# Decoder on eight cores: output projection one round later, cross-attention's offsets and copies rearranged, feed-forward with short lags

## The chip, the cores and the metric

The kernel runs as one program on the eight cores of a Trainium2 chip. Each core has TensorE (PE; its weight loads are listed apart as PEld), VectorE (DVE), ScalarE (ACT), GpSimd (POOL) and SyncE (SP), which works in the order of its own queue and meets the others through semaphores. The time is device microseconds of the slowest core. The cores don't exchange data: the feed-forward layer needs the largest absolute value over all sequences, so every core computes the first two attention layers for all 128 sequences, and from then on mostly its own 16.

## The reference

x is 128 sequences of 64 tokens with 128 channels. There are two decoder layers, each `x + attention(layernorm(x))`, `x + cross_attention(layernorm(x), ctx)`, `x + ffn(layernorm(x))`. The change touches the three parts of the first layer:

```python
# self-attention: 16 query heads of 64, one shared key/value head
sim = einsum('bhid,bjd->bhij', q, k) + bias * sqrt(64)      # causal
out = softmax(sim) @ v ; out.reshape(B, N, 1024) @ Wout + bout
# cross-attention: 16 heads of 8
scores = einsum('bhnd,bhtd->bhnt', q, k) / sqrt(8) + mask
out = (softmax(scores) @ v).reshape(B, N, 128) @ Wo.T + bo
# feed-forward, quantised: scale = sigmoid(clip) * max|x| / 127, over the whole tensor
xq = clip(round(x / scale), -128, 127) * scale
h  = quant(silu(xq @ Wg.T) * (xq @ Wu.T)) ; h @ Wd.T        # width 352
```

The later parts (a narrow self-attention, a wide cross-attention, a linear layer with tanh) are not edited.

## The kernel before

A tile is two sequences, 128 tokens on 128 partitions; `NT` is 64 tiles, `OWN` 8. The residual stream X stays in SBUF. Each stage is a block in which every engine runs its own list of pieces. `skewed(engine, n, [(lag, piece), ...])` writes it out: in round u every piece works on tile t = u - lag, in the order of the list. So the list is the order of the engine's queue, and the lags set how many rounds lie between two steps of a tile. `after(engine, sem, t, back)` waits until the step counted by `sem` is done for tile t - back; the other waits are written as `wait_ge(sem, count)`, where a count of c stands for tiles 0 to c - 1. An engine executes strictly in its queue's order, so a waiting instruction holds all behind it.

*Wide self-attention* (`wide_self_attention`, L531). TensorE's round is scores(u-4), turn(u-2), queries (u-3), attend(u-7), key_value(u-3), queries (u-3), output(u-7). ScalarE's is apply(u-1), exponent(u-5), turned(u-2), queries(u-3), reorder(u-2), outT(u-7), key_value(u-3), queries(u-3). `output` (L661) multiplies the attention result oT, copied out of PSUM by outT (L721), with Wout; its result, the turned tile and the keys and values share one PSUM bank, `misc`. It waits for o_done of its tile, for kv_done and xlo_done of later tiles, since these still read `misc`, and for the residual before.

*Narrow cross-attention* (`narrow_cross_attention`, L1190). TensorE's round is attend(u-8), output(u-9), scores(u-3), turn(u-1), project(u-2), turn_probs(u-6); ScalarE's apply(u-1), apply_ffn(u-11), exponent(u-5), turned(u-1) (L1338), queries_keys(u-2) (L1345, L1347), values(u-2) (four copies at L1355), probsT(u-6); VectorE's, as it shows in the trace, layer-norm statistics, the two offsets (L1404, L1452), normalise(u-8) (reciprocal L1424, product L1427), aggregate_ffn, residual(u-9) (L1432), in every fourth round largest_ffn, softmax(u-3) (L1413, L1418). GpSimd subtracts the maxima, computes the inverse deviations (L1502) and spreads the keys (L1509).

Two PSUM banks are shared. Bank m1 holds the turned tile and attend's results (num, den); bank m2 the queries, keys and values and output's result. So `attend(t)` waits for

```python
pe.wait_ge(xT_done, min(t + 7, NT))      # the turned tiles up to t + 6 are copied out
```

`turn(t)` waits for o_done of t - 7, and `project(t)` last of all for `after(pe, x_done, t, 7)`, the residual of tile t - 7. ScalarE's values (`v_done`), keys and queries are waited for by the next projection.

*Feed-forward* (`ffn`, L1530). 16 groups of 4 tiles. ScalarE scales and rounds (L1764), GpSimd clips and makes integers (L1676, L1682), TensorE transposes them with lag 3 and multiplies with lag 4, ScalarE applies silu (L1777), VectorE forms the hidden values with lag 5 (`hidden`, L1616) and their maximum with lag 6 (L1625). Between these TensorE and ScalarE compute 32 units of keys and values for the second layer's cross-attention. When the maximum is known, the own hidden values are quantised (VectorE `clip`, ScalarE `integers`) and multiplied down.

Of the kernel before, what the change touches and what calls it, by code (L numbers as in the profile page):

```python
# [16 lines left out]
BF16 = mybir.dt.bfloat16  # L17
# [513 lines left out]
def wide_self_attention(k):  # L531
# [8 lines left out]
    with ExitStack() as ctx:  # L540
# [35 lines left out]
        with nc.Block() as block:  # L576
# [8 lines left out]
            def _(pe):  # L585

                def turn(t, ring):
                    after(pe, norm["xn_done"], t)
                    after(pe, xlo_done, t, 1)
                    after(pe, kv_done, t, 2)  # L590
                    after(pe, x_done, t, 6)
                    pe.transpose(xT_psum, norm["xn"][:, t % 2, :], ident).then_inc(norm["xT_psum"], 1)


                def key_value(t, ring):
                    s = t % 2
                    pe.wait_ge(xlo_done, min(t + 2, NT))
                    after(pe, x_done, t, 5)
# [71 lines left out]
                skewed(pe, NT, [(4, scores), (2, turn), (3, queries(0)), (7, attend), (3, key_value), (3, queries(1)), (7, output)], 8)  # L670
# [67 lines left out]
            def _(dve):  # L738
# [99 lines left out]
                skewed(dve, NT, [(7, turn_probs), (0, measure), (0, aggregate), (8, residual), (6, sums), (2, xT_low), (6, invert), (4, bias),  # L838
# [3 lines left out]
            def _(pool):  # L842
# [32 lines left out]
                skewed(pool, NT, [(0, rsqrt), (6, normalise), (7, copy_x), (4, shift), (0, weights_parts)], 8)  # L875
# [314 lines left out]
def narrow_cross_attention(k):  # L1190
# [7 lines left out]
    with ExitStack() as ctx:  # L1198
        sb, ps, sem = allocator(nc, ctx, "ca")
        stats, ff_stats, xn = sb("stats", [P, 2, 6]), sb("ff_stats", [P, 2, 6]), sb("xn", [P, 2, D])  # L1200
        mv, ve, rstd, ff_off = sb("mv", [P, 2, 2, 2]), sb("ve", [P, 2, 2]), sb("rstd", [P, 2, 2]), sb("ff_off", [P, 2])
# [16 lines left out]
        off = sb("off", [P, 2])  # L1218
# [13 lines left out]
        y_psum, x_done, off_done = sem("y_psum"), sem("x"), sem("offset")  # L1232

        with nc.Block() as block:
# [15 lines left out]
            def _(pe):  # L1250
# [9 lines left out]
                def project(t, ring):  # L1260
# [5 lines left out]
                    after(pe, v_done, t, 1, per=4)  # L1266
# [3 lines left out]
                    pe.matmul(m2[:, 2 * P:3 * P], contextT[:, s, :], k["c_wv"][:, :], start=True, stop=True).then_inc(qkv_psum, 1)  # L1270
# [15 lines left out]
                def attend(t, ring):  # L1286
# [3 lines left out]
                    after(pe, v_done, t, per=4)  # L1290
# [28 lines left out]
                def output(t, ring):  # L1319
# [5 lines left out]
                    pe.wait_ge(v_done, 4 * min(t + 7, NT))  # L1325
                    pe.matmul(m2[:, 3 * P:4 * P], oT[:, s, :], k["c_wo"][:, :], start=True, stop=False)
                    pe.matmul(m2[:, 3 * P:4 * P], k["ones"][0:1, :], k["c_row"][0:1, :], start=False, stop=True).then_inc(y_psum, 1)

                skewed(pe, NT, [(8, attend), (9, output), (3, scores), (1, turn), (2, project), (6, turn_probs)], 8)

            @block.scalar
            def _(act):
# [17 lines left out]
                def values(t, ring):  # L1350
                    after(act, zeroed, min(t, 7))
                    after(act, a_psum, t, 8)
                    for r in range(2):
                        for b in range(2):
                            act.activation(vz[r * 64:r * 64 + 64, ring, b, :, :].rearrange("p c (q w) -> p (c q) w", q=2)[:, :, r * HD:r * HD + HD],  # L1355
                                           m2[b * 64:b * 64 + 64, 2 * P:3 * P].rearrange("p (n e d) -> p n e d", e=2, d=HD)[:, :, r, :],
                                           ACT.Copy).then_inc(v_done, 1)
# [15 lines left out]
                def apply(t, ring):  # L1373
# [3 lines left out]
                    act.activation(xn[:, s, :], tile_of(X, t), ACT.Identity, bias=off[:, s:s + 1],  # L1377
# [3 lines left out]
                def apply_ffn(t, ring):  # L1381
                    s = ring % 2
                    after(act, ff_off_done, t)
                    act.activation(tile_of(k["H"], t), tile_of(X, t), ACT.Identity, bias=ff_off[:, s:s + 1],
                                   scale=rstd[:, s, 1:2]).then_inc(ff_normed, 1)

                skewed(act, NT, [(1, apply), (11, apply_ffn), (5, exponent), (1, turned), (2, queries_keys), (2, values), (6, probsT)], 8)

            @block.vector
            def _(dve):  # L1390

                def measure(t, ring):
# [3 lines left out]
                    after(dve, rstd_done, t, 2)  # L1396
                    dve.bn_aggr(mv[:, s, 0, :], stats[:, s, :]).then_inc(mv_done, 1)


                def offset(t, ring):  # L1400
                    s = ring % 2
                    after(dve, rstd_done, t)
                    after(dve, xn_done, t, 2)
                    dve.tensor_scalar(off[:, s:s + 1], mv[:, s, 0, 0:1], rstd[:, s, 0:1], -1.0,  # L1404
                                      ALU.mult, ALU.mult).then_inc(off_done, 1)
# [859 lines left out]
```

## Time and profile before

| | us |
|---|---|
| median of 3 runs (1075.2 to 1076.78) | 1075.91 |
| the profiled execution's own time | 1076.9 |
| its span, first to last instruction, slowest core | 1075.1 |
| spans of the eight cores | 1070.0 to 1075.1 |
| busy: PE, DVE, ACT, POOL | 915.8, 882.0, 769.0, 729.3 |

All cores show nearly the same span and a granted TensorE clock of 0.954 to 0.958. The stages follow each other: setup to some 15 us, wide self-attention, a short preparation at 466 to 473, narrow cross-attention from 474, feed-forward from 806, narrow self-attention of the second layer from 896, wide cross-attention and the last layer to the end. In the timeline a row has the start and the length in us, the engine, the line, the operation and its operands; idle time before it, with what the profile believes ended it, stands in brackets. Several like instructions are merged into one row, x4 for four of them, and the length is then that of all.

### The profile page before, as it was taken

The numbers are of one execution on the slowest core, as the hardware profiler recorded it, in microseconds if no ns is written. First come the engines' busy times: TensorE is split into PE (matmuls) and PEld (weight loads), VectorE is DVE, ScalarE is ACT, GpSimd is POOL, SyncE is SP. The second block draws the span as 40 slices with busy tenths as digits, with TensorE's granted clock in tenths as the row PEclk, the third lists the DMA queues.
The fourth block names the chain that finished last, engine by engine and source line by source line (L and its number), as shares of the span: only waits on it lengthen the run. The fifth ranks groups of instructions, "written<-read, shape, count | busy, mean of one in ns | idle before, by whom it ended". The sixth has DMA issues, their size and how long they took to land. (4 is left out here: it accounts for less than half of the span.)

```text
span 1075.1 us, 43958 instructions; the slowest of 8 cores (1070.0 to 1075.1 us)
## 1 busy us (share of the span) xinstructions
PE 915.8 (85%) x17485; PEld 715.2 (67%) x17489; DVE 882.0 (82%) x1977; ACT 769.0 (72%) x1877; POOL 729.3 (68%) x824
## 2 busy tenths in 40 slices
PE   3799999999999999867999999999977664997885
PEld 3687777777777777745766767676752222885774
DVE  2688898888888898748999999999974998763794
ACT  2566777777776666427989989989858974884673
POOL 2577888888887787629878777777746514893342
PEclk9899999999999999987999999999998996998898
DMA  6610000000000000000101000000000000000000
GB/s 148 171 24 4 2 4 3 4 2 4 3 4 3 4 3 3 2 12 23 25 22 25 22 24 24 22 23 23 23 2 1 1 1 1 2 3 1 3 4 21
DMA packets 38831, 18.68 MB, mean 17 GB/s; under 512 B 16291, under 2 KB 38118, under 8 KB 38630
## 3 DMA queue, kind: packets, MB, share of 16 engines
q1 hardware_dynamic: 38196, 15.79, 6.0%
q8 instruction: 143, 2.34, 1.0%
q14 instruction: 58, 0.48, 0.1%
q10 hardware_dynamic: 434, 0.07, 0.0%
HBM read 15.32 MB, written 0.52 MB: 15 GB/s over the span
## 5 line engine op out<-in xcount | busy, mean ns | idle before, releaser
L860 POOL TENSOR_TENSOR sa_sc<-sa_sc,sa_rs 128x1024 f32<-128x1024 f32 x64 | 121.8, 1903 | 70.0 <-DVE sa_rs L786 70.0
L661 PE MATMUL sa_misc<-w_h,sa_oT 128*128 128x128 f32 x1024 | 129.7, 280 | 32.4 <-ACT sa_oT L721 32.4
L661 PEld LDWEIGHTS sa_misc<-w_h,sa_oT 128*128 128x128 f32 x1024 | 119.2, 191 | 43.0 <-ACT sa_oT L721 43.0
L854 POOL TENSOR_TENSOR sa_sc<-sa_sc,sa_mx 128x1024 f32<-128x1024 f32 x64 | 122.8, 1919 | 14.9 <-DVE sa_mx L775 10.4
L1486 POOL TENSOR_TENSOR ca_sc<-ca_sc,ca_mx 128x1024 f32<-128x1024 f32 x64 | 121.7, 1901 | 7.0 <-DVE ca_mx L1418 7.0
L707 ACT ACTIVATE sa_sc<-sa_sc 128x1024 f32<-128x1024 f32 x64 | 67.7, 1057 | 66.4 <-POOL sa_sc L854 66.4
L618 PE MATMUL sa_qq<-sa_xT,w_a_wq 128*128 128x128 f16 x1536 | 110.2, 223 | 0.1
L618 PEld LDWEIGHTS sa_qq<-sa_xT,w_a_wq 128*128 128x128 f16 x1536 | 98.8, 102 | 1.2 <-issue 0.3
L700 ACT ACTIVATE sa_qT<-sa_qq 128x512 f32<-128x512 f32 x128 | 76.8, 600 | 27.9 <-PE sa_qq L618 27.7
L1509 POOL TENSOR_TENSOR ca_kz<-ca_kT,w_constant 128x512 f32<-128x512 f32 x64 | 66.7, 1043 | 43.5 <-ACT ca_kT L1345 43.1
L1413 DVE TENSOR_TENSOR ca_sc<-ca_ss,ca_mask 128x1024 f32<-128x1024 f32 x64 | 78.0, 1219 | 7.9 <-PE ca_ss L1282 7.4
L760 DVE STREAM_TRANSPOSE sa_pt<-sa_sc 128x1024 f32<-128x1024 f32 x64 | 79.0, 1234 | 4.0 <-POOL sa_sc L860 4.0
L721 ACT ACTIVATE sa_oT<-sa_oo 128x1024 f32<-128x1024 f32 x64 | 65.5, 1024 | 21.1 <-PE sa_oo L648 21.0
L775 DVE TENSOR_REDUCE sa_mx<-sa_sc 128x16 f32<-128x1024 f32 x64 | 78.1, 1221 | 2.2
L1418 DVE TENSOR_REDUCE ca_mx<-ca_sc 128x16 f32<-128x1024 f32 x64 | 78.1, 1220 | 2.2
L636 PE MATMUL sa_ss<-sa_kv,sa_qT 64*64 64x64 f32 x4096 | 76.0, 224 | 3.1 <-ACT sa_qT L700 3.1
L768 DVE SCALAR_TENSOR_TENSOR sa_sc<-sa_ss,w_a_bias 128x512 f32<-128x512 f32 x128 | 78.4, 654 | 0.1
L780 DVE TENSOR_REDUCE sa_sm<-sa_sc 128x16 f32<-128x1024 f32 x64 | 77.3, 1208 | 0.0
L636 PEld LDWEIGHTS sa_ss<-sa_kv,sa_qT 64*64 64x64 f32 x4096 | 67.2, 137 | 11.1 <-issue 3.9
L648 PE MATMUL sa_oo<-sa_pt,sa_kv 32*64 32x256 f32 x2048 | 71.9, 388 | 0.8 <-DVE sa_pt L760 0.8
L1370 ACT ACTIVATE ca_pt<-ca_pp 128x512 f32<-128x512 f32 x128 | 69.4, 594 | 2.8 <-PE ca_pp L1314 1.2
L1314 PE MATMUL ca_pp<-w_constant,ca_sc 128*128 128x128 f32 x512 | 67.3, 275 | 0.0
(310 smaller groups left out, 2474.2 us busy)
## 6 DMA issues: line engine op xcount, KB each, us to landing
ca_contextT<-in_ctx_dram SPq DMA_DIRECT2D x64, 64.0 KB, 2.0
w_x<-in_x_dram SPq DMA_DIRECT2D x7, 512.0 KB, 9.5
ca_mask<-in_mask_BxSxS_ff_dram SPq DMA_DIRECT2D x64, 32.0 KB, 1.8
w_h<-in_L_attn_Wq_dram SPq DMA_DIRECT2D x1, 512.0 KB
w_h<-in_L_attn_Wout_dram SPq DMA_DIRECT2D x1, 512.0 KB
raw_x_wq<-in_L_xattn_Wq_dram SPq DMA_DIRECT2D x1, 512.0 KB
raw_x_wk<-in_L_xattn_Wk_dram SPq DMA_DIRECT2D x1, 512.0 KB
raw_x_wv<-in_L_xattn_Wv_dram SPq DMA_DIRECT2D x1, 512.0 KB
```

The source lines that it names most:

```text
L618: last = pe.matmul(qq[:, c * P:(c + 1) * P], k["a_wq2"][:, a, ch * P:(ch + 1) * P], xT[:, s, b, 0:P], start=n == 0, stop=n == 2)
L636: last = pe.matmul(ss[e][i, ch * S:(ch + 1) * S], qT[r, s, ch, i], kv[r, ring, b, :], start=True, stop=True)
L661: last = pe.matmul(y_psum_at, oT[:, s, c, :], k["a_wo"][:, c, :], start=c == 0, stop=c == 7)
L760: dve.transpose(pt[:, t % 2, :, :, :].rearrange("p e c j -> p (e c j)"), sc[:, t % 4, :, :, :].rearrange("p e c j -> p (e c j)")).then_inc ...
L768: dve.scalar_tensor_tensor(out=sc[:, t % 4, e, :, :], in0=ss[e][:, :].rearrange("p (c j) -> p c j", j=S), scalar=scale, in1=k["a_bias"][:, ...
L775: dve.tensor_reduce(mx[:, t % 2, :], sc[:, t % 4, :, :, :].rearrange("p e c j -> p (e c) j"), AX.X, ALU.max).then_inc(max_done, 1)
L780: dve.tensor_reduce(sm[:, t % 2, :], sc[:, t % 4, :, :, :].rearrange("p e c j -> p (e c) j"), AX.X, ALU.add).then_inc(sum_done, 1)
L854: pool.tensor_tensor(v, v, bcast(mx[:, t % 2, :], 2, S), ALU.subtract).then_inc(shifted, 1)
L860: pool.tensor_tensor(v, v, bcast(rs[:, t % 2, :], 2, S), ALU.mult).then_inc(prob_done, 1)
L1413: dve.tensor_tensor(sc[:, ring % 4, :, :].rearrange("p (a h) j -> p a h j", a=4), ss[:, :, 0:256].rearrange("p a (h j) -> p a h j", j=S), ...
L1418: dve.tensor_reduce(mx[:, s, :], sc[:, ring % 4, :, :], AX.X, ALU.max).then_inc(max_done, 1)
L1486: pool.tensor_tensor(sc[:, ring % 4, :, :], sc[:, ring % 4, :, :], bcast(mx[:, s, :], 2, S), ALU.subtract).then_inc(shifted, 1)
```

## The change

In wide self-attention `output` goes from lag 7 to 8, `residual` from 8 to 9, `copy_x` from 7 to 8, and the counts that go with them are raised by one. ScalarE's list stays.

In narrow cross-attention the two offsets -mean * rstd move from VectorE to GpSimd, behind the power. The value product is issued as four products of 64 columns, which place the even heads on partitions 0 to 63 and the odd ones on 64 to 127, so that two copies of 64x128 replace four of 64x64. `project` stands before `turn` on TensorE, and `turned` behind queries, keys and values on ScalarE. The output's bias row is added by one bf16 product with 96 rows (three parts of the row, times 1/32), in place of an fp32 product with one row; `split_row` prepares the parts once.

In the feed-forward layer GpSimd does all three quantising steps with lag 0, TensorE transposes with lag 1 and multiplies with lag 2, hidden values come with lag 2 and maxima with lag 3. Four key/value units are issued ahead of the groups. The maximum of a group is taken by two reductions, so the memset of the unused rows goes. GpSimd quantises two of the six hidden pieces at the end. Two one-column activations load the tables of Silu and Exp early.

```diff
--- wide_self_attention: waits of turn, key_value, output; lists of PE, DVE, POOL
-                    after(pe, x_done, t, 6)
+                    after(pe, x_done, t, 7)
...
-                    pe.wait_ge(kv_done, min(t + 5, NT))
-                    pe.wait_ge(xlo_done, min(t + 6, NT))
+                    pe.wait_ge(kv_done, min(t + 6, NT))
+                    pe.wait_ge(xlo_done, min(t + 7, NT))
...
-                skewed(pe, NT, [(4, scores), (2, turn), (3, queries(0)), (7, attend), (3, key_value), (3, queries(1)), (7, output)], 8)
+                skewed(pe, NT, [(4, scores), (2, turn), (3, queries(0)), (7, attend), (3, key_value), (3, queries(1)), (8, output)], 8)
...
--- narrow_cross_attention, TensorE
-                    pe.matmul(m2[:, 2 * P:3 * P], contextT[:, s, :], k["c_wv"][:, :], start=True, stop=True).then_inc(qkv_psum, 1)
+                    for b in range(2):
+                        for r in range(2):
+                            at = 2 * P + b * 64
+                            last = pe.matmul(m2[r * 64:r * 64 + 64, at:at + 64].rearrange("p (n d) -> p n d", d=HD), contextT[:, s, b * 64:b * 64 + 64],
+                                             k["c_wv"][:, :].rearrange("p (n e d) -> p e n d", e=2, d=HD)[:, r, :, :], start=True, stop=True)
+                    last.then_inc(qkv_psum, 1)
...
-                    pe.matmul(m2[:, 3 * P:4 * P], k["ones"][0:1, :], k["c_row"][0:1, :], start=False, stop=True).then_inc(y_psum, 1)
+                    pe.matmul(m2[:, 3 * P:4 * P], row_ones[:, :], row_parts[:, :], start=False, stop=True).then_inc(y_psum, 1)
...
-                skewed(pe, NT, [(8, attend), (9, output), (3, scores), (1, turn), (2, project), (6, turn_probs)], 8)
+                skewed(pe, NT, [(8, attend), (9, output), (3, scores), (2, project), (1, turn), (6, turn_probs)], 8)
--- ScalarE
                     for r in range(2):
-                        for b in range(2):
-                            act.activation(vz[r * 64:r * 64 + 64, ring, b, :, :] ...
+                        rows = slice(r * 64, r * 64 + 64)
+                        act.activation(vz[rows, ring, :, :, :] ... m2[rows, 2 * P:3 * P] ...
...
-                skewed(act, NT, [(1, apply), (11, apply_ffn), (5, exponent), (1, turned), (2, queries_keys), (2, values), (6, probsT)], 8)
+                skewed(act, NT, [(1, apply), (11, apply_ffn), (5, exponent), (2, queries_keys), (2, values), (1, turned), (6, probsT)], 8)
--- VectorE loses offset and offset_ffn, GpSimd's rsqrt(step) gains
+                    after(pool, rstd_done, step)
+                    if step < NT:
+                        pool.tensor_scalar(off[:, s, 0:1], mv[:, s, 0, 0:1], rstd[:, s, 0:1], -1.0, ALU.mult, ALU.mult).then_inc(off_done, 1)
+                    if step >= FF_LAG:
+                        pool.tensor_scalar(off[:, s, 1:2], mv[:, s, 1, 0:1], rstd[:, s, 1:2], -1.0, ALU.mult, ALU.mult).then_inc(ff_off_done, 1)
--- ffn
-                skewed(dve, NG, [(5, hidden(0)), (5, hidden(1)), (5, hidden(2)), (6, largest)], 4)
+                skewed(dve, NG, [(2, hidden(0)), (2, hidden(1)), (2, hidden(2)), (3, largest)], 4)
...
-                    pool.tensor_scalar(xq[:, s, :], xr[:, s, :], MAGIC, None, ALU.subtract).then_inc(q_done, 1)
+                    pool.tensor_scalar(xq[:, s, :], xr[:, s, :], -MAGIC, 1.0, ALU.add, ALU.mult).then_inc(q_done, 1)
...
-                skewed(pool, NG, [(1, clipped), (1, integers)], 4)
+                skewed(pool, NG, [(0, rounded), (0, clipped), (0, integers)], 4)
...
-                skewed(pe, NG, [(3, turn), (4, products(0)), (0, keys_values), (4, products(1)), (4, products(2))], 4)
+                for unit in range(EARLY):
+                    key_value_unit(unit)
+                skewed(pe, NG, [(2, products(0)), (2, products(1)), (1, turn), (2, products(2)), (2, keys_values)], 4)
...
-                skewed(act, NG, [(0, scaled), (3, turned), (0, keys_values), (4, silu)], 4)
+                skewed(act, NG, [(1, turned), (2, silu), (2, keys_values)], 4)
```

## Rows read from the trace of the kernel before

**Rows 1.** the lines view, 100 to 400 us: shapes xcount | busy us, mean ns | idle, releaser

```profile
L661 PE MATMUL sa_misc<-w_h,sa_oT 128*128 128x128 f32 x720 | 91.1, 280 | 20.5 <-ACT sa_oT L721 20.5
```

**Rows 2.** the timeline of a self-attention round: start us, us, engine, line [idle before]

```profile
302.00 1.02 ACT L721 ACTIVATE sa_oT<-sa_oo 128x1024 f32<-128x1024 f32 x1 [0.18 <-PE sa_oo L648]
302.92 0.38 ACT L692 ACTIVATE sa_kv<-sa_misc 128x256 f32<-128x256 f32 x1
303.40 2.02 PE L661 MATMUL sa_misc<-w_h,sa_oT 128*128 128x128 f32 x16 [0.45 <-ACT sa_oT L721]
```

**Rows 3.** busy us (instructions) by stretch: PE, PEld, DVE, ACT, POOL, then clock, DMA, GB/s

```profile
600.00:700.00 100.00, 92.91 (x1688) 68.47 (x1673) 97.62 (x231) 89.55 (x246) 77.81 (x83) 1.00 0.09 23
```

**Rows 4.** the timeline of VectorE in cross-attention: tile 1, one round, tile 57

```profile
507.71 0.96 DVE L1424 RECIPROCAL ca_rden<-ca_m 128x128 f32<-128x128 f32 x1 [0.33 <-PE ca_m L1303]
...
604.08 0.20 DVE L1404 TENSOR_SCALAR ca_off<-ca_mv,ca_rstd 128x1 f32<-128x1 f32 x1
604.19 0.20 DVE L1452 TENSOR_SCALAR ca_ff_off<-ca_mv,ca_rstd 128x1 f32<-128x1 f32 x1
604.31 0.95 DVE L1424 RECIPROCAL ca_rden<-ca_m 128x128 f32<-128x128 f32 x1
605.29 0.29 DVE L1427 TENSOR_TENSOR ca_oT<-ca_m,ca_rden 128x128 f32<-128x128 f32 x1
...
605.59 0.26 DVE L1432 TENSOR_TENSOR w_x<-ca_m,w_x 128x128 f32<-128x128 f32 x1
...
779.32 0.96 DVE L1424 RECIPROCAL ca_rden<-ca_m 128x128 f32<-128x128 f32 x1 [0.39 <-PE ca_m L1303]
```

**Rows 5.** the timeline of VectorE in feed-forward, first hidden and last maximum

```profile
823.43 2.06 DVE L1616 SCALAR_TENSOR_TENSOR ff_hidden<-ff_u,ff_sup,w_x 128x512 f32<-128x512 f32 x3 [14.14 <-ACT w_x L1777]
...
886.16 0.17 DVE L1660 TENSOR_REDUCE ff_top<-ff_amax 128x1 f32<-128x16 f32 x1
```

**Rows 6.** the timeline of TensorE at the end of self-attention

```profile
463.07 2.05 PE L661 MATMUL sa_misc<-w_h,sa_oT 128*128 128x128 f32 x16 [1.23 <-ACT sa_oT L721]
```

**Rows 7.** the timeline of TensorE in the same cross-attention round

```profile
603.11 0.65 PE L1299 MATMUL ca_m<-ca_pt,ca_vz 128*32 128x64 f32 x32
...
605.73 0.30 PE L1257 MATMUL ca_m<-w_constant,ca_xn 128*128 128x128 f32 x1
606.07 0.46 PE L1268 MATMUL ca_m<-ca_xT,w_c_wq 128*128 128x128 f32 x2
...
606.59 0.39 PE L1270 MATMUL ca_m<-w_c_wv,ca_contextT 128*128 128x128 f32 x2
606.81 1.04 PE L1314 MATMUL ca_pp<-w_constant,ca_sc 128*128 128x128 f32 x8
607.78 0.65 PE L1299 MATMUL ca_m<-ca_pt,ca_vz 128*32 128x64 f32 x32
```

**Rows 8.** the timeline of ScalarE in the same round

```profile
606.51 0.27 ACT L1338 ACTIVATE ca_xT<-ca_m 128x128 f32<-128x128 f32 x1
607.01 0.37 ACT L1345 ACTIVATE ca_kT<-ca_m,w_c_bk 128x128 f32<-128x128 f32 x1 [0.23 <-PE ca_m L1270]
607.28 0.36 ACT L1347 ACTIVATE ca_qT<-ca_m,w_c_bq 128x128 f32<-128x128 f32 x1
607.53 0.94 ACT L1355 ACTIVATE ca_vz<-ca_m 64x64 f32<-64x64 f32 x4
```

**Rows 9.** the lines view of feed-forward, 802 to 896 us

```profile
L1682 POOL TENSOR_SCALAR ff_whole_numbers<-ff_xr 128x512 bf16<-128x512 f32 x16 | 23.8, 1490 | 1.3
L1777 ACT ACTIVATE w_x<-ff_g,ff_sgate 128x512 f32<-128x512 f32 x32 | 20.5, 685 | 4.3 <-PE ff_g L1712 4.3
L1676 POOL TENSOR_SCALAR ff_xr<-ff_xr 128x512 f32<-128x512 f32 x16 | 9.8, 614 | 21.9 <-ACT ff_xr L1764 21.8
```

**Rows 10.** the timeline of feed-forward, table load and first key/value units

```profile
821.30 1.28 ACT L1777 ACT_TABLE_LOAD   x1
806.96 2.78 PE L1727 MATMUL ff_kv<-w_x_wv,w_cT 128*64 128x512 f16 x12
```

More of the change, by code:

```diff
@@ L597, in key_value @@
                     pe.wait_ge(xlo_done, min(t + 2, NT))
-                    after(pe, x_done, t, 5)
+                    after(pe, x_done, t, 6)
                     for n, (a, b) in enumerate(PARTS):
@@ L836, in value_biases @@
                         dve.tensor_tensor(prep["xbvB"][:, :, :], bcast(k["ones"][:, :], 1, 8), bcast(prep["xbv"][:, :], 2, P), ALU.mult)
-                skewed(dve, NT, [(7, turn_probs), (0, measure), (0, aggregate), (8, residual), (6, sums), (2, xT_low), (6, invert), (4, bias),
+                skewed(dve, NT, [(7, turn_probs), (0, measure), (0, aggregate), (9, residual), (6, sums), (2, xT_low), (6, invert), (4, bias),
                                  (4, row_max), (2, spread_bias), (0, ffn_weights), (0, value_biases)], 8)
@@ L873, in weights_parts @@
                         pool.tensor_tensor(low, whole, high, ALU.subtract)
[L875 removed]
+                skewed(pool, NT, [(0, rsqrt), (6, normalise), (8, copy_x), (4, shift), (0, weights_parts)], 8)
 def wide_cross_attention(k):
@@ L1265, in project @@
                     after(pe, k_done, t, 1)
-                    after(pe, v_done, t, 1, per=4)
+                    after(pe, v_done, t, 1, per=2)
                     after(pe, x_done, t, 7)
@@ L1289, in attend @@
                         pe.wait_ge(one, 4)
-                    after(pe, v_done, t, per=4)
+                    after(pe, v_done, t, per=2)
                     after(pe, p_done, t, per=2)
@@ L1376, in apply @@
                     after(act, xT_psum, t, 2)
-                    act.activation(xn[:, s, :], tile_of(X, t), ACT.Identity, bias=off[:, s:s + 1],
+                    act.activation(xn[:, s, :], tile_of(X, t), ACT.Identity, bias=off[:, s, 0:1],
                                    scale=rstd[:, s, 0:1]).then_inc(xn_done, 1)
@@ L1395, in measure @@
                     after(dve, stats_done, t)
-                    after(dve, rstd_done, t, 2)
+                    after(dve, off_done, t, 2)
                     dve.bn_aggr(mv[:, s, 0, :], stats[:, s, :]).then_inc(mv_done, 1)
[L1400 to L1405, printed above, removed]
                 def softmax(t, ring):
@@ L1588, in units_of @@
         def units_of(g):
-            return 2 if g < 3 else 3 if g == 3 else 1
-        first_unit = [sum(units_of(f) for f in range(g)) for g in range(NG + 1)]
+            return 2 if g in (3, 6, 9, 12) else 1
+        EARLY = 4
+        BY_POOL = ((1, 1), (1, 2))
+        first_unit = [EARLY + sum(units_of(f) for f in range(g)) for g in range(NG + 1)]
         last_units = range(min(first_unit[NG], UNITS), UNITS)
@@ L1671, in _, with rounded @@
             def _(pool):
+                def rounded(g, s):
+                    after(pool, q_done, g, 4)
+                    pool.tensor_scalar(xr[:, s, :], group_of(H, g), sinv[:, 0:1], MAGIC, ALU.mult, ALU.add).then_inc(r1, 1)
                 def clipped(g, s):
@@ L1742, in down @@
                 def down(g, s):
-                    after(pe, dq_done, g, per=3)
+                    pe.wait_ge(dq_done, 3 if g == 0 else 3 * OG - len(BY_POOL))
+                    if g > 0:
+                        pe.wait_ge(late_done, len(BY_POOL))
                     for n in range(GROUP):
@@ L1760, in _ @@
             def _(act):
-                def scaled(g, s):
-                    after(act, q_done, g, 4)
-                    act.activation(xr[:, s, :], group_of(H, g), ACT.Copy, bias=MAGIC, scale=sinv[:, 0:1]).then_inc(r1, 1)
                 def turned(g, s):
@@ L1802, in _ @@
                 act.activation(identb[:, :], ident, ACT.Copy).then_inc(e_done, 1)
+                act.activation(spare[:, :], k["f_clip"][:, 0:1], ACT.Silu)
+                for unit in range(EARLY):
+                    key_value_unit(unit)
                 act.wait_ge(scales[0], 5)
-                skewed(act, NG, [(0, scaled), (3, turned), (0, keys_values), (4, silu)], 4)
+                skewed(act, NG, [(1, turned), (2, silu), (2, keys_values)], 4)
+                act.activation(spare[:, :], k["f_clip"][:, 0:1], ACT.Exp)
                 for unit in last_units:
```

72 lines of the change are left out of this document (51 added, 21 removed).

## The prediction, made before the change was run

> **What bounds the kernel now.** I read the page's slices first, to see the stages follow each other, then the busy times by stretch, the grouped lines, and last the timeline of single rounds: the change touches waits, and only single rounds show those. The stages it touches run from about 20 to 465 us (wide self-attention), 474 to 805 (narrow cross-attention) and 806 to 896 (feed-forward).
>
> In self-attention the reader should see a round of 300/45 = 6.67 us (720 output matmuls, 16 a round) with one TensorE stall each, 20.5/45 = 0.46 us, which the view puts down to the copy oT (L721) [rows 1]. The single round says otherwise: the oT copy ends at 303.02, the key/value copy L692 behind it on ScalarE at 303.30, and the output matmul starts at 303.40 [rows 2]. In all 45 rounds I looked at it started 0.09 to 0.10 us after L692 (once 0.29), and 0.37 after L721. What ends the stall is `output`'s other wait, for kv_done.
>
> In cross-attention VectorE is 97.6% busy, TensorE 93%, at full clock [rows 3]. From the reciprocal of tile 1 (507.71) to that of tile 57 (779.32) are 56 rounds: 271.6/56 = 4.85 us [rows 4]. Call the start of a round's reciprocal R.
>
> In feed-forward VectorE idles 14.14 us until the first `hidden`, then runs 16 groups from 823.43 to 886.16, 3.9 us each [rows 5].
>
> **Self-attention, part by part.** `output`, `residual` and `copy_x` each go one round later, and output's kv_done wait rises from t+5 to t+6 tiles. With t one smaller, that is the same tile's key/value copy, of the same round. ScalarE's order is not edited: outT(u-7) still stands ahead of key_value(u-3). So output(u-8) no longer needs this round's oT, but still needs a copy queued behind it, and starts 0.10 us after L692 as before. The steady round stays 6.67 us: 0 us. If I misread which wait is last, the 0.37 us between the two ends is the most a round gives, some 57 x 0.37 = 21 us. At the ends: one early round lacks an output (0 to -2 us, an output being 2.02 us [rows 2]); in the drain, where keys are long done, the stall of 1.23 us before the last output [rows 6] goes, but another output then stands ahead of it (+0.8 us, 2.02 less 1.23). I take -1 us in all, between -2 and +1.
>
> **Cross-attention.** What is lighter: the two offsets leave VectorE. They start 0.11 us apart and free 604.31 - 604.08 = 0.23 us a round, not 0.40 [rows 4], since instructions overlap. GpSimd takes them on, between the pow and `blocks`. It is 78% busy [rows 3], so 1.07 us of a round are free for two products that take VectorE 0.2 each [rows 4]; I take 0, and only beyond that twofold and more would it bind. The bias row as one bf16 matmul lightens TensorE, outside the loop below; ScalarE loses two of four value copies. The one-time split of the row (8 small VectorE operations of the residual's size, 0.26 [rows 4], some 2 us) falls where VectorE waits for the first scores: 0, at most +2. VectorE alone would then allow 4.85 - 0.23 = 4.62 us.
>
> What is new is a loop. TensorE now does project(u-2) before turn(u-1), and ScalarE keys, queries and values before `turned`. But `attend` keeps its wait for xT_done of tile t+6: the turn of the round just before, since its result shares PSUM bank m1 with the turned tile. Before, `turned` came ahead of the projection's copies and was long done. Now attend must wait for the whole of: residual, projection, keys copy, queries copy, two value copies, turned. And the residual waits for attend's reciprocal. Its length:
>
> R to the end of the residual: 605.85 - 604.31 = 1.54 us [rows 4]. To the projection's start: 0.15, as from the end of oT (605.58) to the turn (605.73) [rows 4, 7]; before, it was 0.22 behind the residual, the turn between. Projection to its result: before 606.98 - 606.07 = 0.91; the value product in four 64-column pieces, two beside each other, streams as many columns' worth, and changes the array's tile shape. I take 1.00; ends 0.90 and 1.25 (no overlap of the pieces, four times about 0.11 in place of 0.22 [rows 7], and a tenth or so for the change). To the keys copy 0.03, keys to queries 0.27, queries to values 0.25 [rows 7, 8]. Two value copies of 64x128: the four of 64x64 took 0.94, 0.24 apart; a 128x128 copy takes 0.27 [rows 8]. I take 0.27 each, 0.54; ends 0.48 and 0.60. Turned 0.27, and 0.10 from ScalarE to TensorE as in [rows 2]. Attend's start to the next reciprocal: 604.31 - 603.11 = 1.20 [rows 4, 7].
>
> Sum: 1.54 + 0.15 + 1.00 + 0.03 + 0.27 + 0.25 + 0.54 + 0.27 + 0.10 + 1.20 = 5.35 us. Ends: 5.19 (0.90, copies 0.48) and 5.73 (the projection after 0.22, 1.25, copies 0.60). This is above what VectorE wants even in every fourth round, where largest_ffn adds a 512-column pass of at most 0.69 [rows 9] (4.62 + 3/4 x 0.69 = 5.14), so every round takes it, and VectorE's and ScalarE's savings turn to idle time. 56 x (5.35 - 4.85) = +28 us; ends +19 and +49. Without the wait for turned, TensorE would start attend after turn_probs: 1.54 + 0.15 + 1.00 + 0.25 (ends 0.12 and 0.34) for a turn no longer hidden in the wait for the residual + 0.97 for turn_probs [rows 7] = R + 3.9, against R + 4.15 with the wait. The drain's nine rounds gain about 0.1 us each: -1.
>
> The array-shape term is where a rule speaks. Before, projection, turn_probs and turn all are 128x128; the gap from the last transposes (0.97 for eight) to the 32-column attend doesn't show a drain by itself [rows 7]. The Trainium skill (TensorEngine Tiling (Array Packing), Key Properties) says that changing the tiling mode drains TensorE; each round would then pay two drains more, around the value product. By it the projection term is nearer its upper end; without any drain it is 0.90 and the round 5.25. ScalarE is the other place: the 64x64 copies start 0.24 us apart [rows 8]. The skill (ScalarE: Activation LUTs, What ACT_TABLE_LOAD costs) gives an ACTIVATE without pointer operands 186 ns + 0.833 ns per element, 93 ns overlapped; its estimate for 128 elements is 0.20 us each and the round 5.21. Both leave the sign.
>
> **Feed-forward.** The lags fall from 3, 4, 5 to 1, 2, 2 rounds; rounding moves from ScalarE to GpSimd. VectorE remains the bound of the 16 groups: the reduction in two parts adds at most one issue of about 0.1 us a group (+0 to 1.6 us). GpSimd's three passes are 2.1 us at 0.61 each, or 3.9 if rounding and the final subtraction take the 1.49 of L1682 [rows 9], still no more than VectorE's round. The gain is the start. Before, the first hidden began at 823.43. After, four key/value units come first, at 2.78/2 us each from 806.96, to about 812.4 [rows 10]; then six steps, each at most a 512-column pass of 0.69 with its handover in it (transposes, copy, products, the next group's transposes and copy, which precede silu, and silu) [rows 9], some 3.7 us: 816.1. The table load of 1.28 us [rows 10] is over by then. The second group waits for one more such pass, some 1 us, and the groups some 0.4 us in all for the split. So 7.3 - 1.4 = -6 us; ends -3 (GpSimd slow in all passes) and -8. The two quantised pieces given to GpSimd change little, as the end waits for ScalarE's last key copies, which move with the rest: 0. The Exp table loaded early may give narrow self-attention 0 to 1.3 us; I take 0.5.
>
> **Sum.** Own time 1076.9 us, the span of 1075.1 and 1.8 around it, 1.0 over the median 1075.91. Self-attention -1, cross-attention +28 - 1, feed-forward -6, table -0.5: +19.5, and 1075.9 + 19.5 = 1095 us.
>
> **Rivals.** *Faster: the xT wait is met in time.* If the reordered copies came early enough, VectorE or TensorE would bound at 4.62 to 4.70 us; 56 x -0.2 = -11, with the rest -20: 1056 us. For it: VectorE 97.6% busy and 0.23 taken off. Against: ScalarE executes in order, and its keys copy starts only 0.03 us after the projection's result [rows 7, 8], so nothing can run ahead; it decides if turned ends before R + 3.4 (4.62 less 1.20). 10%. *TensorE alone*: the residual wait and the turn bind, the copies don't: 4.88 us (0.90 for the projection, 0.12 for the turn) to 5.1, in the middle 5.0: 56 x 0.15 = +8, then -8.5: 1076 us, no change. Against: with the same projection the copies outlast turn and turn_probs by 0.2 us [rows 7, 8]. 5%. *Self-attention gives its whole stall as well*: 1095 - 21 = 1074 us; the 45 equal distances to L692 speak against it, 3%. *Dearer: pieces of the value product one after another, or TensorE's clock falling with its idle time* (it was 1.00 here [rows 3]): 5.73 us, +21, 1116 us. 4%.
>
> **How the numbers follow.** The forecast has 78%: 1095 us, its own range 1080 to 1110. That range leaves out the 1056, the cases near 1075 and the dear one, together with a little of its own tails about 2 in 10, so it stands. A difference under 0.2% (2.2 us) can't be told from none. Faster: 10 + 3 + 3 (of the case around 1076) = 16%; same 2%, the rest of that case; slower 82%.
>
> **What would show it.** In cross-attention: rounds of 5.3 to 5.4 us without the long fourth one; TensorE idle before attend's first matmul, released by the ScalarE copy `turned`; turned directly behind the value copies; VectorE down from 97.6% to about 81% (4.73 less 0.40 busy, of 5.35). In self-attention: rounds still 6.67 us, output 0.1 us behind the key/value copy. In feed-forward: first hidden some 7 us earlier, then 3.9 us a group. A cross-attention round under 4.85 us makes the prediction wrong, as does a self-attention round under 6.5.

## The result, and the profile after

The changed kernel takes 1115.42 us (median), the kernel before 1076.35 us in the same rounds: ratio 1.0369, 95% interval 1.0354 to 1.0383. It is slower, as forecast, but by 39 us where 19 were predicted, and outside the range of 1080 to 1110. In some executions the cores of one die show a lower granted clock and take longer: the medians here are of all executions, which shifts them by at most 1.3 us, and the ratios and rows are of executions and cores without it. The profiled execution of the changed kernel took 1114.8 us, its span was 1113.0 on the slowest core (1108.2 to 1113.0 on the eight).

First the lines view of wide self-attention, 100 to 400 us (instructions | busy us, mean ns | idle before), the answer to [rows 1]:

```profile
L661 PE MATMUL sa_misc<-w_h,sa_oT 128*128 128x128 f32 x720 | 91.0, 280 | 20.3 <-ACT sa_oT L721 20.3
```

Then 100 us of cross-attention by stretch, with the columns of [rows 3]:

```profile
600.00:700.00 100.00, 78.43 (x1578) 57.26 (x1575) 81.35 (x167) 71.86 (x180) 76.73 (x107) 1.00 0.08 20
```

Self-attention did not move. In cross-attention TensorE, VectorE and ScalarE all fell by 14 to 18 points at full clock: no engine is the bound, a chain through several is. The timeline shows it, with a self-attention round ahead (as [rows 2]) and feed-forward behind (as [rows 5]):

```profile
300.38 1.02 ACT L721 ACTIVATE sa_oT<-sa_oo 128x1024 f32<-128x1024 f32 x1 [0.19 <-PE sa_oo L648]
301.30 0.38 ACT L692 ACTIVATE sa_kv<-sa_misc 128x256 f32<-128x256 f32 x1
301.78 2.02 PE L661 MATMUL sa_misc<-w_h,sa_oT 128*128 128x128 f32 x16 [0.45 <-ACT sa_oT L721]
...
507.78 0.96 DVE L1425 RECIPROCAL ca_rden<-ca_m 128x128 f32<-128x128 f32 x1 [0.62 <-PE ca_m L1311]
...
602.56 0.96 DVE L1425 RECIPROCAL ca_rden<-ca_m 128x128 f32<-128x128 f32 x1 [1.05 <-PE ca_m L1311]
...
603.85 0.26 DVE L1433 TENSOR_TENSOR w_x<-ca_m,w_x 128x128 f32<-128x128 f32 x1
604.26 0.46 PE L1271 MATMUL ca_m<-ca_xT,w_c_wq 128*128 128x128 f32 x2 [0.66 <-DVE w_x L1433]
...
604.87 0.45 PE L1276 MATMUL ca_m<-w_c_wv,ca_contextT 128*64 128x64 f32 x8
605.37 0.37 ACT L1355 ACTIVATE ca_kT<-ca_m,w_c_bk 128x128 f32<-128x128 f32 x1 [1.52 <-PE ca_m L1276]
605.63 0.36 ACT L1357 ACTIVATE ca_qT<-ca_m,w_c_bq 128x128 f32<-128x128 f32 x1
605.88 0.56 ACT L1365 ACTIVATE ca_vz<-ca_m 64x128 f32<-64x128 f32 x2
606.47 0.28 ACT L1348 ACTIVATE ca_xT<-ca_m 128x128 f32<-128x128 f32 x1
606.99 0.65 PE L1307 MATMUL ca_m<-ca_pt,ca_vz 128*32 128x64 f32 x32 [0.54 <-ACT ca_xT L1348]
608.14 0.96 DVE L1425 RECIPROCAL ca_rden<-ca_m 128x128 f32<-128x128 f32 x1 [1.05 <-PE ca_m L1311]
...
820.64 0.96 DVE L1425 RECIPROCAL ca_rden<-ca_m 128x128 f32<-128x128 f32 x1 [1.45 <-PE ca_m L1311]
...
857.05 2.06 DVE L1633 SCALAR_TENSOR_TENSOR ff_hidden<-ff_u,ff_sup,w_x 128x512 f32<-128x512 f32 x3 [7.82 <-ACT w_x L1815]
860.93 2.06 DVE L1633 SCALAR_TENSOR_TENSOR ff_hidden<-ff_u,ff_sup,w_x 128x512 f32<-128x512 f32 x3 [1.81 <-ACT w_x L1815]
...
868.77 2.06 DVE L1633 SCALAR_TENSOR_TENSOR ff_hidden<-ff_u,ff_sup,w_x 128x512 f32<-128x512 f32 x3
...
873.35 2.06 DVE L1633 SCALAR_TENSOR_TENSOR ff_hidden<-ff_u,ff_sup,w_x 128x512 f32<-128x512 f32 x3 [0.79 <-ACT w_x L1815]
...
923.32 0.18 DVE L1680 TENSOR_REDUCE ff_top<-ff_amax 128x1 f32<-128x32 f32 x1
...
925.35 0.80 DVE L1653 TENSOR_SCALAR w_h<-w_h 128x512 f32<-128x512 f32 x1
```

From one reciprocal (602.56) to the next (608.14) each step begins where the one before ends: residual, projection, keys, queries, values, turned (L1348), attend (L1307), reciprocal. Both engines at the ends wait for it, TensorE 0.54 and VectorE 1.05 us. The 56 rounds from tile 1 to tile 57 take 820.64 - 507.78 = 312.86 us, 5.59 each, against 4.85 [rows 4].

The span grew by 37.9 us. By place (after less before): self-attention to its last residual -0.9; from there to tile 1's reciprocal +1.0; the 56 rounds +41.25; cross-attention's drain (to the reciprocal of the last tile) -0.15; from there to the first hidden -7.5; the sixteen groups +3.5 (62.73 to 66.27 us); the last maximum to narrow self-attention's first statistics +0.8; the rest -0.1.

### The profile page after: what moved, and what is told of

Its sections match the earlier page's. It is cut to its first block and busy times, and to the rows that moved or that the text cites. A ratio compares the mean times of both kernels' runs of the same rounds, so it can differ in the third digit from the quotient of the medians.

```text
span 1113.0 us, 44370 instructions; the slowest of 8 cores (1108.2 to 1113.0 us)
## 1 busy us (share of the span) xinstructions
PE 900.4 (81%) x17804; PEld 706.0 (63%) x17809; DVE 870.4 (78%) x1869; ACT 735.0 (66%) x1733; POOL 760.9 (68%) x973
## 5 line engine op out<-in xcount | busy, mean ns | idle before, releaser
L860 POOL TENSOR_TENSOR sa_sc<-sa_sc,sa_rs 128x1024 f32<-128x1024 f32 x64 | 121.8, 1903 | 67.9 <-DVE sa_rs L786 67.9
L1425 DVE RECIPROCAL ca_rden<-ca_m 128x128 f32<-128x128 f32 x64 | 61.3, 958 | 57.1 <-PE ca_m L1311 57.1
L1355 ACT ACTIVATE ca_kT<-ca_m,w_c_bk 128x128 f32<-128x128 f32 x64 | 23.6, 368 | 101.0 <-PE ca_m L1276 101.0
L721 ACT ACTIVATE sa_oT<-sa_oo 128x1024 f32<-128x1024 f32 x64 | 65.6, 1025 | 20.8 <-PE sa_oo L648 20.8
```

The costliest lines, as they stand in the source:

```text
L860: pool.tensor_tensor(v, v, bcast(rs[:, t % 2, :], 2, S), ALU.mult).then_inc(prob_done, 1)
```

## The experiments

Each ratio is against the kernel before on the same chip, with its 95% interval. "A round" is, in cross-attention, the mean of the 56 rounds between the reciprocals of tiles 1 and 57, on the slowest core of the profiled execution.

### The order in cross-attention

**One list back: ScalarE.**

```diff
-skewed(act, NT, [..., (5, exponent), (2, queries_keys), (2, values), (1, turned), (6, probsT)], 8)
+skewed(act, NT, [..., (5, exponent), (1, turned), (2, queries_keys), (2, values), (6, probsT)], 8)
```

> The changed kernel with one list put back: on ScalarE `turned` stands ahead of the projection's copies again, TensorE's list stays changed. Theory (a loop through ScalarE's order: attend waits for turned, turned for four copies, these for the projection, that for the residual): the copies leave the loop, and it closes on TensorE instead. From the changed kernel's round at 602.56: residual's end 1.55, projection 0.15 later, its value part 0.61 in, 0.38 to the turn, 0.17 to turn_probs, 0.97 to attend, 1.15 to the next reciprocal = 4.98 us a round; 56 x (4.98 - 5.58) = -33 us, about 1082 us. Rival (the value product in four 64-column pieces is what costs, whatever the order on ScalarE): the round stays 5.4 to 5.6 us, 1105 to 1115 us.

Measured: 1083.59 us, ratio 1.0074 (1.0049 to 1.0099); a round 4.985. TensorE's timeline, one round:

```profile
600.32 0.46 PE L1271 MATMUL ca_m<-ca_xT,w_c_wq 128*128 128x128 f32 x2 [0.67 <-DVE w_x L1433]
...
601.48 1.04 PE L1322 MATMUL ca_pp<-w_constant,ca_sc 128*128 128x128 f32 x8
602.44 0.65 PE L1307 MATMUL ca_m<-ca_pt,ca_vz 128*32 128x64 f32 x32
```

TensorE waits for the residual before the projection and no longer before attend, which follows the last transposes at once. The copies are out of the loop, and TensorE closes it, at the length worked out.

**The other list back: TensorE.**

```diff
-skewed(pe, NT, [..., (3, scores), (2, project), (1, turn), (6, turn_probs)], 8)
+skewed(pe, NT, [..., (3, scores), (1, turn), (2, project), (6, turn_probs)], 8)
```

> The changed kernel with the other list put back: on TensorE the turn stands ahead of project again, ScalarE's list stays changed. Theory (ScalarE's order closes the loop): turned still waits behind keys, queries and values, so the round stays 5.58 us, at most 0.07 more for the turn between residual and projection: 1115 us, within 4. Rival (TensorE's order is what lengthened the round): it falls towards 4.9 us, near 1078 us.

Measured: 1122.37 us, ratio 1.0442 (1.0426 to 1.0457); a round 5.70, 0.11 longer, where at most 0.07 were allowed for. Putting TensorE's order back gains nothing while ScalarE's stays as changed; it costs, since the projection stands behind the turn (0.34 from the turn's start to the projection's).

**Both lists back.** Both edits above.

> The changed kernel with both cross-attention lists put back; everything else of the change stays. Theory: no loop over turned is left. TensorE's chain is that of the kernel before plus 0.16 us for the pieces of the value product: 3.47 + 0.16 from reciprocal to attend, and 1.15 to 1.20 on: 4.8 us, VectorE alone 4.8 in the mean over four rounds; together 4.80 to 4.90 a round. 56 x (4.85 - 5.58) = -41 us: 1074 us (1070 to 1078). Rival (something else in the change slows cross-attention: GpSimd's two offset products, or the array shape of the value product): the round stays over 5.1 us, over 1088 us.

Measured: 1080.42 us, ratio 1.0052 (1.0037 to 1.0067); a round 4.97, between theory and rival (the range of the theory ended at 1078). The loop over `turned` is gone, yet the kernel is still slower than before. The timeline of TensorE, one round:

```profile
605.40 0.30 PE L1260 MATMUL ca_m<-w_constant,ca_xn 128*128 128x128 f32 x1 [0.48 <-DVE ca_oT L1428]
...
607.76 0.65 PE L1307 MATMUL ca_m<-ca_pt,ca_vz 128*32 128x64 f32 x32
```

From the turn to attend there is no pause but 2.36 us of work, against 2.05 in the kernel before (605.73 to 607.78 in [rows 7]). The value product in pieces was the suspect.

**The two lists alone, on the kernel before.** The same swap as in the change, with the whole value product, four copies, and the offsets on VectorE.

> The kernel before with the two cross-attention lists swapped as in the change, and nothing else: value product whole, four value copies, offsets on VectorE. Theory: the same loop with four copies in it: 1.54 to the residual's end, 0.15, 0.91 to the projection's result, 0.03, 0.27, 0.25, 0.94 for four copies, 0.27 for turned, 0.24 from ScalarE to attend, 1.20 to the next reciprocal = 5.80 us a round; 56 x (5.80 - 4.85) = +53 us, about 1129 us, dearer than the whole change. Rival (the order costs little, the new pieces cost): 4.9 to 5.1 us, 1079 to 1090 us.

Measured: 1128.28 us, ratio 1.0495 (1.0479 to 1.0510); a round 5.806. The order of the two lists alone costs 53 us, more than the whole change; with this order in place the rest of the cross-attention change makes the round shorter: 5.806 against 5.587. In its round the four copies took 0.97 us to the start of turned (0.59 for two in the changed kernel), and the keys copy began 0.94 us behind the projection (1.11 with the pieces): -0.38 and +0.17 make the 0.21 between them, which leaves nothing for the offsets' move.

### Two terms of the loop

**The value product whole, with both lists back.**

```diff
-for b in range(2):
-    for r in range(2):
-        last = pe.matmul(m2[r * 64:r * 64 + 64, at:at + 64]..., contextT[:, s, b * 64:b * 64 + 64], ...)
-last.then_inc(qkv_psum, 1)
+pe.matmul(m2[:, 2 * P:3 * P], contextT[:, s, :], k["c_wv"][:, :], start=True, stop=True).then_inc(qkv_psum, 1)
```

and four copies of 64x64 in `values`, so the edit changes the product and the copies together.

> The changed kernel with both cross-attention lists put back, and the value product whole again with its four value copies; offsets stay on GpSimd, the bias row stays one bf16 product. With both lists back the round was 4.96 to 5.0 us, 0.15 over what I had expected, TensorE going from the turn to attend without a pause. Theory (the pieces cost TensorE time: 0.61 instead of 0.52 before the value product, 0.39 instead of 0.22 behind it, 1.02 instead of 0.97 for turn_probs, 0.31 us a round): the round falls to 4.67 to 4.8 us, 56 x -0.25 = -14 us to 1066 us (1063 to 1070). Rival (the rest lies in the handovers over GpSimd's offsets or in VectorE's order): it stays at 4.95 us, 1080 us.

Measured: 1065.68 us, ratio 0.9907 (0.9894 to 0.9920); a round 4.73. TensorE's timeline:

```profile
602.52 0.30 PE L1260 MATMUL ca_m<-w_constant,ca_xn 128*128 128x128 f32 x1 [0.40 <-DVE ca_oT L1424]
602.86 0.46 PE L1271 MATMUL ca_m<-ca_xT,w_c_wq 128*128 128x128 f32 x2
603.16 0.39 PE L1272 MATMUL ca_m<-ca_contextT,w_c_wk 128*128 128x128 f32 x2
603.38 0.39 PE L1273 MATMUL ca_m<-w_c_wv,ca_contextT 128*128 128x128 f32 x2
603.60 1.04 PE L1317 MATMUL ca_pp<-w_constant,ca_sc 128*128 128x128 f32 x8
604.57 0.65 PE L1302 MATMUL ca_m<-ca_pt,ca_vz 128*32 128x64 f32 x32
```

The reader should compare starts, not durations: key product to value product 0.22 us here, 0.32 in pieces (604.55 to 604.87 in the changed kernel); value product to the next 0.22 against 0.38; turn to attend 2.05 again against 2.36. So the pieces cost TensorE 0.3 us a round. The four copies don't hold attend here, as TensorE goes to it from the transposes without idle time. By the Trainium skill (TensorEngine Tiling (Array Packing), Key Properties) a change of the tiling mode drains TensorE; the trace agrees in sign, 0.1 us ahead of the pieces and 0.16 behind them, though it can't part a drain from the pieces' own time. What is left of the change here (offsets on GpSimd, the bias row as one bf16 product) pays once TensorE is out of the way: 4.73 against 4.85; the two weren't tried apart.

**The counter's increment.** In the changed kernel, `attend`:

```diff
+gate(k, pe)
 after(pe, v_done, t, per=2)
 after(pe, p_done, t, per=2)
 after(pe, o_done, t, 1)
 pe.wait_ge(xT_done, min(t + 7, NT))
-gate(k, pe)
```

> The changed kernel with one line moved: in cross-attention's attend the increment of the counter that nothing waits for (gate) stands ahead of the four waits instead of between the last wait and the first matmul. Theory (that instruction sits in the loop: ScalarE's turned to attend took 0.24 us, where copies elsewhere reach TensorE in 0.10): the round falls by 0.14 us, 56 x 0.14 = -8 us, 1107 us. Rival (0.24 is what a start of the 32-column attend after a wait takes, with or without it): 1115 us.

Measured: 1108.32 us, ratio 1.0299 (1.0279 to 1.0320); a round 5.468, 0.12 shorter. The timeline of ScalarE and TensorE:

```profile
604.32 0.28 ACT L1348 ACTIVATE ca_xT<-ca_m 128x128 f32<-128x128 f32 x1
...
604.74 0.65 PE L1307 MATMUL ca_m<-ca_pt,ca_vz 128*32 128x64 f32 x32 [0.43 <-ACT ca_xT L1348]
```

From the end of turned (604.60) to attend 0.14 us, against 606.99 - 606.75 = 0.24 in the changed kernel. One instruction that does nothing for the result, between the wait and the matmul, cost 7 us.

### Wide self-attention

**The part of the change alone, on the kernel before.**

> The kernel before with the wide self-attention part of the change alone (output, residual and copy_x one round later, ScalarE's list as it was). Theory: the output product still waits for the key/value copy queued behind oT, the round stays 6.66 us, and only the ends move: -0.9 us by the changed kernel's trace, 1074.5 us (ratio 0.999). Rival (the later output frees its stall): -21 us, 1054 us.

Measured: 1075.12 us, ratio 1.0001 (0.9991 to 1.0010): no change that can be measured, and no sign of 21 us.

**ScalarE's list alone, on the kernel before.**

```diff
-skewed(act, NT, [..., (2, reorder), (7, outT), (3, key_value), (3, queries(1)), ...], 8)
+skewed(act, NT, [..., (2, reorder), (3, key_value), (7, outT), (3, queries(1)), ...], 8)
```

> The kernel before with only ScalarE's list of wide self-attention changed (key_value ahead of outT), output not moved. Theory: the output product then needs this round's oT, which is queued behind the key/value copy: it starts 0.9 us later than the second query product's end (1.02 us of the oT copy behind the key/value copy), against 0.45 before; the round grows by some 0.4 us, 57 x 0.4 = +23 us, 1098 us (1085 to 1105). With output moved as well the same list gave 28 us: neither edit pays alone. Rival (the list alone is what pays): 1048 us.

Measured: 1092.66 us, ratio 1.0164 (1.0147 to 1.0181), 18 us slower, inside the range and under the 23 worked out; a round 6.96 instead of 6.67. The lines view, 100 to 400 us:

```profile
L661 PE MATMUL sa_misc<-w_h,sa_oT 128*128 128x128 f32 x688 | 88.2, 281 | 30.9 <-ACT sa_oT L721 30.9
```

Here the stall of 30.9/43 = 0.72 us is truly that of oT: in all 43 rounds the output product starts 0.05 us after L721 ends, and 0.96 to 0.97 after L692.

**Both together: the same list in the changed kernel.**

> The changed kernel with ScalarE's list of wide self-attention changed: key_value stands ahead of outT. Theory (what ends TensorE's stall before the output product is the key/value copy, queued behind the oT copy that this round's output no longer needs): the output then starts right behind the second query product, 0.4 us earlier a round; the round falls from 6.66 to 6.2 to 6.3 us, 57 x 0.4 = -23 us: 1092 us (1089 to 1097). Rival 1 (the stall is ended by something else): 6.66, 1115 us. Rival 2 (another engine takes over at once: ScalarE's second query copy comes 0.35 later): 6.5 to 6.6 us, 1106 to 1112 us.

Measured: 1087.07 us, ratio 1.0099 (1.0082 to 1.0115), 28 us under the changed kernel; more than expected. A round fell from 6.67 to 6.18 in the mean of 40. The lines view, same stretch:

```profile
L661 PE MATMUL sa_misc<-w_h,sa_oT 128*128 128x128 f32 x777 | 98.4, 280 | 0.0
```

and the timeline:

```profile
289.11 0.83 PE L618 MATMUL sa_qq<-sa_xT,w_a_wq 128*128 128x128 f16 x12
289.31 0.39 ACT L692 ACTIVATE sa_kv<-sa_misc 128x256 f32<-128x256 f32 x1 [0.50 <-PE sa_misc L604]
289.60 1.02 ACT L721 ACTIVATE sa_oT<-sa_oo 128x1024 f32<-128x1024 f32 x1
289.80 2.02 PE L661 MATMUL sa_misc<-w_h,sa_oT 128*128 128x128 f32 x16
```

The output still starts 0.10 us behind the end of L692 (289.70), but this now comes while the query product is streaming: the stall is 0.0 and TensorE is 99.6% busy from 200 to 300 us. The later output was a precondition that was made and never used.

### Feed-forward

**Its part alone, on the kernel before.**

> The kernel before with the feed-forward part of the change alone. By the traces of before and after its part is -7.5 to the first hidden, +3.5 in the sixteen groups, +0.8 between the last maximum and the first statistics of narrow self-attention, 0 behind: -3.2 us, 1072.9 us (ratio 0.997). Rival (in the changed kernel the stage came out cheaper or dearer for what stood ahead of it): -6 or 0.

Measured: 1072.88 us, ratio 0.9968 (0.9957 to 0.9980): the part gives 3 us, alone as in the whole. On four of its cores, the slowest among them, the sixteen groups took 67.8 to 67.9 us, on the other four 66.3; more on this difference in the last section.

**One key/value unit in every group.**

```diff
-            return 2 if g in (3, 6, 9, 12) else 1
+            return 1
```

> The changed kernel with one key/value unit in every feed-forward group (the four groups with two give one up); the four units left over go behind the groups, ahead of the turn that the second scale needs. Theory (in groups 3, 6, 9 and 12 ScalarE copies two units, silu comes late, and VectorE waits 0.79 us): every group takes 3.92 us, the time from first hidden to the last maximum falls from 66.3 to 63.7 us; the four units behind cost 0.6 to 1.6 of it, so 1114 us for the whole, between -2.6 and 0 of the changed kernel. Rival (the longer groups come from GpSimd's three passes or the split reduction): 66.3 us as before.

Measured: 1115.18 us, ratio 1.0369 (1.0353 to 1.0386), the time unchanged. On cores 1, 5 and 7 the sixteen groups took 64.35 to 64.36 us, against 66.26 to 66.28 in the changed kernel, and the three waits of 0.79 us are gone: 1.9 us. What follows, to the first statistics of narrow self-attention, grew by 0.7 to 1.3 us on them, for the four units moved there. The theory on the groups holds, at 1.9 rather than 2.6 (three groups waited, not four); it buys almost nothing.

**No pieces on GpSimd.**

```diff
-        BY_POOL = ((1, 1), (1, 2))
+        BY_POOL = ()
```

> The changed kernel without the two quantised pieces on GpSimd: VectorE and ScalarE do all six again. Theory (VectorE's passes were slowed by GpSimd's, 0.80 to 0.91 instead of 0.48 and 0.71 instead of 0.43, so the two pieces taken from it saved nothing): with them back each pass takes 0.43 to 0.48, and the time from the second maximum to narrow self-attention's first statistics falls from 11.3 to some 10.6 us. Rival (the passes are slow for another reason, 0.8 each): it grows by 1.5 to 3 us. On the whole time at most 1 us either way, 1115 us; the trace decides, not the time.

Measured: 1115.68 us, ratio 1.0368 (1.0350 to 1.0387). The timeline of VectorE on core 5 (granted clock 0.960 over the run, as in the changed kernel's):

```profile
922.85 0.18 DVE L1680 TENSOR_REDUCE ff_top<-ff_amax 128x1 f32<-128x32 f32 x1
...
924.87 0.43 DVE L1653 TENSOR_SCALAR w_h<-w_h 128x512 f32<-128x512 f32 x1
925.21 0.48 DVE L1651 TENSOR_SCALAR w_h<-ff_hidden,ff_sinv 128x512 f32<-128x512 f32 x1
...
933.96 0.29 DVE L2030 BATCH_NORM_STATS2 na_stats<-w_x 128x6 f32<-128x128 f32 x1 [0.76 <-PEq L170]
```

With GpSimd silent the second pass takes 0.43 where the changed kernel's took 0.80 (L1653 at 925.35). On core 5 of the changed kernel it took 0.80 as well (from 922.08), and the stretch 931.57 - 920.05 = 11.52 us. Here it is 933.96 - 922.85 = 11.11, 0.4 us shorter; the theory had 0.7, but TensorE then waits for ScalarE's integers. So the mechanism is shown, and it is worth 0.4 us.

### The combination

**Lists back, value product whole, and key_value ahead of outT.**

> The changed kernel with both cross-attention lists put back, the value product whole with four copies, and ScalarE's key_value ahead of outT in wide self-attention. The two gains lie in different stages, so they should add: 1065.7 us (lists and value product) less 28.3 us (self-attention, 1115.4 - 1087.1) = 1037.4 us (1034 to 1041), ratio 0.965. Rival (self-attention's tail and cross-attention's start share engines, or the clock falls with the fuller TensorE): 1045 us or more.

Measured: 1038.32 us, ratio 0.9662 (0.9647 to 0.9676). The gains add, and this is 36 us better than the kernel before (1074.67 in the same rounds).

**The same with the increment ahead of the waits.**

> The kernel just described with, in addition, the gate increment of cross-attention's attend ahead of its waits. There the wait for turned is met in time and attend starts when TensorE is through with turn_probs; theory: the increment is then decoded while the array still works, and nothing changes, 1037 us, same as without within 1 us. Rival (the increment holds TensorE 0.1 us a round wherever it stands): 56 x 0.1 = 6 us less, 1031 us.

Measured: 1038.40 us, ratio 0.9655 (0.9639 to 0.9672), the same: where attend waits for nothing, the increment is free.

## Why the prediction was wrong

The sign, the mechanism and its place were right; the size was short by 18.4 us of span (37.9 against 19.5), and the range ended too early.

- *Self-attention, -1 us, with the stall ended by the key/value copy*: measured -0.9 in the trace, and nothing measurable alone. Both single edits and the pair show that the wait named was the right one.
- *The loop, 5.35 us*: the step that failed. It measured 5.58 in the round above, and 5.59 in the mean; 56 rounds made that +41 in place of +28, 13 of the 18 us. Term by term: ScalarE to attend 0.24, not the 0.10 taken from a pair of other instructions in [rows 2]; +0.14, of which the increment between them is 0.10 in these rows (0.12 in the mean round); what makes the other 0.04 isn't shown. Project to result 1.06 (604.26 to 605.32), not 1.00. The two value copies and the start of turned behind them 0.59 from L1365 to L1348, not 0.54, and not 0.40 by the prediction's second figure of 0.20 each. The rest was off by at most 0.05 a term, both ways, and adds to -0.02.
- *The ends of the loop, 5.19 and 5.73*: they held the measured 5.59, but the range for the time was cut at 1110 us, though the case at 5.73 stood at 1116 with 4%. That this case's time is the measured one is chance: neither of its conditions came about, as project to result took 1.06 us, not 1.25, and the granted clock was 1.00. The handover had no end of its own: the kernel's code shows an instruction between the wait and the matmul that the pair in [rows 2] does not have. A term repeated 56 times needs an upper end for each handover; 0.14 us there is 8 us of time.
- *VectorE's and ScalarE's savings turn to idle time*: they did, but that VectorE stands at 81.35%, as forecast to about 81, is luck. The forecast took 0.40 us off the 4.73 busy us of a round, although the two overlapping offsets free 0.23 by its own rows, and divided by 5.35; measured are 4.55 busy us in 5.59. With the loop and the pieces gone the round is 4.73, 0.12 under that of before; the offsets' move and the bias row as one bf16 product weren't parted in that.
- *The value product in pieces costs little*: inside the loop +0.06 on top of the 0.09 allowed. Where TensorE bounds, it is 0.3 us a round of its work and 0.24 of the round (4.97 against 4.73), a term that the "TensorE alone" rival of 4.88 to 5.1 held in effect: 4.985 measured with ScalarE's list put back.
- *Start and drain of cross-attention, 0 and -1*: +1.0 and -0.15. The start was within its stated end of +2; which of its instructions took it wasn't tried. By the traces it isn't the lists: with them alone on the kernel before, the stretch from the last residual of self-attention to tile 1's reciprocal is 42.4 to 42.5 us on the eight cores (42.1 to 42.3 before), and with both back and the value product whole it is still 42.9 to 43.3. The offsets' move, the split of the row (seven operations in the kernel, not the eight counted) and the bias product remain.
- *Feed-forward, -6 us*: -3.2. The start gave 7.5, as forecast (7.3). The groups cost 3.5, not 1.4: 0.5 at the second group, about 1.1 where the reduction is split (3.93 a group instead of 3.85, VectorE never idle), and 1.9 for the two-unit groups, a wait that the prediction did not look for. The tail cost 0.8, not 0: 0.4 of it by VectorE's passes beside GpSimd's, the rest without a cause shown.
- *Exp table, -0.5*: nothing can be seen of it (-0.1 in all behind the feed-forward part).

## What to carry to other kernels

When a wait is the binding one, write out the whole loop it closes, with every handover as a term of its own and an upper end for each: with an instruction between the wait and the first matmul, the handover is not the one measured elsewhere. Which wait ends a stall is seen by the distance to each candidate over many rounds, and freeing it can take two edits (the consumer later, the copy earlier), of which each alone gives nothing or loses. A list order that is harmless on one engine has to be checked against what other engines wait for in it: the two lists here cost 53 us by themselves.

## What the runs showed of the hardware

- A counter's increment between TensorE's last wait and its first matmul: 0.24 us from the end of ScalarE's copy to the matmul, 0.14 without. Where TensorE was busy until then, no difference (1038.3 and 1038.4 us).
- VectorE's pass over 128x512 fp32 in SBUF (L1653): 0.43 us alone, 0.80 beside GpSimd's passes. In the kernel before, VectorE's operation on two columns (L1650) began during GpSimd's memset and ended 0.02 us behind it, on all eight cores (rows below, of core 4); in the changed kernel, which has no such memset, it took 0.17 us. By the Trainium skill (SBUF — State Buffer, SBUF: two separate sides) VectorE, in its two-port modes, and GpSimd share a port pair that whichever starts first holds for its whole instruction while the other is blocked. The traces agree in that VectorE's operations named here were longer only while GpSimd ran; in which mode they ran, no row tells.
- A clock dip on one core alone: with one unit per group, core 0 (the slowest) was granted 0.73 from 857 to 863 us; partly at the lower of TensorE's two levels (1.2 GHz), while cores 1, 5 and 7 had 1.00. A 512-column product (L1751) took up to 0.63 us there and 0.39 behind it, and the second group came 5.41 us after the first instead of 3.88. Core 0 so kept only 0.4 of the 1.9 us that the others gained. It isn't the edit that does it: with the feed-forward part alone on the kernel before, cores 3, 4, 5 and 7 show the same (0.72 on core 7 from 814 to 820 us, the second group 5.3 to 5.4 us after the first) and the other four don't (1.00 on core 0, 3.88). What sets it off isn't shown.

```profile
806.29 1.80 POOL L1684 MEMSET ff_hidden<- 32x2048 f32 x1 [2.30 <-POOLq L170]
806.54 1.57 DVE L1650 TENSOR_SCALAR ff_sig<-ff_sig 128x2 f32<-128x2 f32 x1
```
